# One expert stage of a mixture-of-experts tower: TensorE's program written out for all 64 experts in place of a loop over four

### What does this kernel compute?

```python
# T = 16384 tokens of width 128, E = 64 experts, F = 512, top 2 of 64
h = token_conv(x)                       # a gather of table rows
h = h + gated_attention(layernorm(h))
x = h_norm + attention(layernorm(h_norm))   # 8 heads; h_norm = layernorm(h)
x2 = layernorm(x) * ln2_g + ln2_b
gate_v, gate_i = top_k(softmax(x2 @ wr), 2)
buf[e, pos] += x2 rows sent to expert e      # C = 1024 slots an expert
h = gelu(einsum('ech,ehf->ecf', buf, w1) + b1)
y = einsum('ecf,efh->ech', h, w2) + b2
out = h_in + x + gated sum of each token's two rows of y
```

### Which lines change?

TensorE's program of the expert stage is given by `experts_in_line` in place of `experts`: 66 steps one behind the other with constants for indices and waits, and no loop. The step itself (`body`), its branches on the count and the other engines' programs stay as they are: SyncE, ScalarE and VectorE loop, GpSimd has no loop. With a constant index the waits of `after` compare with constants, or are left out where they ask for nothing.

```diff
--- before.py
+++ after.py
@@ -1310,7 +1310,7 @@
                     by_count(pe, count, later)
 
             pe.wait_ge(s.counted, 1)
-            experts(body, pe, 2, 1)
+            experts_in_line(body, pe, 2, 1)
 
         def scalar(act):
             nc.scalar.activation(s.warm[:], s.vec[:, 0:1], ACT.Gelu_apprx_tanh)
```

### What does the profiler show before the change?

How to read it: one execution, slowest core, us unless ns; L and a number is a source line. 1 busy time by engine, 2 the same in 40 slices (tenths; PEclk the granted TensorE clock), 3 DMA queues, 4 the chain that set the end, 5 groups by cost and what they waited for, 6 DMA issues and landing times.

```text
span 1348.9 us, 36031 instructions
## 1 busy us (share of the span) xinstructions
PE 1118.6 (83%) x11153; PEld 907.0 (67%) x11154; DVE 921.6 (68%) x2786; ACT 850.0 (63%) x1803; POOL 798.0 (59%) x967
## 2 busy tenths in 40 slices
PE   1999999998699999999999997346998888898600
PEld 0678888887478777777778776235787777777500
DVE  2889889887469999999999987512233333333287
ACT  1677777775488999889998996212434344344365
POOL 6878778762224777777777777733353344543433
PEclk9999999999999999999999999568999999999855
DMA  8888888770111222211221111115545555546499
GB/s 244 259 262 265 253 264 268 245 247 1 71 49 65 87 72 83 74 63 63 74 86 58 58 58 66 47 44 164 170 140 188 193 188 169 184 135 211 138 355 328
DMA packets 126168, 202.03 MB, mean 150 GB/s; under 512 B 18717, under 2 KB 89920, under 8 KB 123952
## 3 DMA queue, kind: packets, MB, share of 16 engines
q1 hardware_dynamic: 101776, 151.27, 33.2%
q0 software_dynamic: 24224, 48.72, 11.9%
HBM read 100.11 MB, written 96.01 MB: 145 GB/s over the span
## 4 chain that ended last, share of the span: by engine, by line
PE 66%; issue 9%; DMA 7%; DVE 7%; ACT 6%; POOL 2%; SPq 2%; DVEq 1%; ACTq 0%; POOLq 0%
PE c_ph L1268 7%; PE b_s L685 5%; PE b_s L700 4%; PE b_v L722 4%; ACT b_et L853 4%; PE c_pyl L1277 4%; PE a_bank L273 4%; PE a_bank L248 4%; PE a_bank L281 4%; DMA d_got<-back 3%; PE c_ph L1294 3%; PE c_py L1305 3%; PE c_py L1277 2%; PE a_bank L254 2%; PE a_bank L255 2%
## 5 line engine op out<-in xcount | busy, mean ns | idle before, releaser
L606 POOL DMA_INDIRECT slots<-b_rows,b_sidx x256 | 257.0, 1004 | 91.1 <-issue 88.1
L1339 ACT ACTIVATE c_ht<-c_ph,b 128x128 f32<-128x128 f32 x256 | 73.0, 368 | 196.4 <-PE c_ph L1294 196.4
L1419 POOL DMA_INDIRECT back<-c_yl,c_dl x97 | 94.7, 976 | 157.0 <-DVE c_yl L1373 133.5
L217 POOL DMA_INDIRECT a_emb<-in_table,ids x128 | 144.0, 1125 | 41.7 <-issue 41.1
L986 DVE TENSOR_REDUCE b_mxp<-b_s 128x16 f32<-128x2048 f32 x64 | 146.4, 2288 | 26.5 <-PE b_s L685 24.2
L853 ACT ACTIVATE b_et<-b_s 128x2048 f32<-128x2048 f32 x64 | 120.0, 1875 | 28.5 <-PE b_s L700 28.5
L628 POOL TENSOR_TENSOR b_rs<-b_ve,expo 128x12 f32<-128x12 f32 (+2 forms) x37 | 76.0, 2054 | 74.3 <-DVE b_nm L1081 73.9
L1331 ACT ACTIVATE c_htl<-c_ph,b 128x384 f32<-128x384 f32 (+3 forms) x132 | 73.6, 574 | 56.1 <-PE c_ph L1268 53.8
L1419 POOL DMA_INDIRECT back<-c_y,c_d x64 | 62.7, 980 | 67.3 <-DVE c_y L1389 53.2
L1268 PE MATMUL c_ph<-c_xtl,w 128*128 128x384 f32 (+3 forms) x264 | 90.8, 495 | 14.1 <-DVE c_xtl L1364 14.1
L1294 PE MATMUL c_ph<-c_xt,w 128*128 128x128 f32 x512 | 73.8, 289 | 25.5 <-issue 21.2
(11 more groups left out here) (172 smaller groups left out, 3069.6 us busy)
## 6 DMA issues: line engine op xcount, KB each, us to landing
w<-in_w SPq DMA_DIRECT2D x64, 576.0 KB, 4.5
slots<-a_zrow SPq DMA_DIRECT2D x64, 528.0 KB, 5.1
back<-b_zeros SPq DMA_DIRECT2D x16, 1024.0 KB
d_got<-back SPq DMA_DIRECT2D x32, 512.0 KB, 5.7
attended<-b_xa SPq DMA_DIRECT2D x32, 256.0 KB, 2.0
c_xs<-attended SPq DMA_DIRECT2D x64, 128.0 KB
out<-d_res POOLq DMA_DIRECT2D x32, 256.0 KB, 5.4
a_prev<-a_emb SPq DMA_DIRECT2D x32, 224.0 KB
```

The lines of the kernel that those rows point to most:

```text
L217: nc.gpsimd.indirect_dma_start(emb[e % AHEAD][:, t, :], None, ins["table"], bass.IndirectOffsetOnAxis(ap=ids[:, e * G + t:e * G + t + 1], ...
L606: nc_g.indirect_dma_start(ins["slots"], bass.IndirectOffsetOnAxis(ap=sidx[:, 2 * (z * G + t) + kk:2 * (z * G + t) + kk + 1], axis=0), rows ...
L1419: nc.gpsimd.indirect_dma_start(ins["back"], bass.IndirectOffsetOnAxis(ap=index, axis=0), rows, None, bounds_check=2 * TOKENS - 1, oob_is_e ...
```

### What were the times without the change?

| what | us |
|---|---|
| median of three runs | 1347.73 (1346.85 to 1354.85) |
| profiled execution: its own time / its span | 1350.57 / 1348.9 |
| TensorE busy over the span | 1118.6 (83%) |
| TensorE's first and last start in the expert stage's first product (L1294) | 893.8 and 1267.5 |
| TensorE busy in 950 to 1000 of the span | 48.14 of 50 |
| TensorE busy in 1050 to 1100 | 42.29 of 50 |
| TensorE idle ahead of L1294 from 880 on, put down to "issue" | 21.2, 13 times |
| TensorE idle ahead of L1268, waiting for VectorE's `c_xtl` | 14.1, 20 times |

### Faster or slower?

Slower: a run takes 4.9% more time than it did.

The kernel with TensorE's expert steps written out takes 1413.72 us (median of four runs, 1413.36 to 1416.14), against 1347.29 for the kernel before beside it: a ratio of 1.049, 95% interval 1.046 to 1.052, so 66 us slower.

A forecast was written before the change was run, and what follows sets the result against it. TensorE was taken to bound the expert stage. Some 30 light steps at 1.7 us more made 51 us, less some 6 us of loop entry and turn: 1347.7 + 45 = 1393 us, 1350 to 1432 in 8 of 10 cases.

The forecast's parts named there:

- The direction: Whole kernel with TensorE's expert steps written out: slower, with a chance of 0.7 for slower by over 1%.
- the main mechanism: TensorE's expert stage: the loop is resident; the written-out program is fetched at about one 16 KB packet a step, skipped branches included.
- The size of a light step: TensorE's light expert steps, written out: from about 2.5 us, with their present waits, to about 4.2, so 1.7 us more each.
- the 4.2 us a step: Loop's first turn in the old trace: five light steps took 20.8 us, two at half clock behind long idle times.
- the number of steps: Expert stage: some 45 of 64 experts light, about 13 of these behind a heavy one, so some 30 steps pay.
- The nine packets: Instruction queue q8 in the loop's first turn: 9 packets while five light steps ran, 922.76 to 943.57.
- Steps with one or two further tiles: Expert steps between light and long: no term in the sum, so 0 us; only some 30 light steps were to pay.
- The step behind a long one: Step after one with three and four more tiles (some 15 us, hiding the fetching): free too, no loss.
- The gain put against it: Ahead of the first product: some 6 us taken off for loop entry and turn, idle 4.58 and 4.15 us before.
- The other side: Expert stage: fetcher runs far enough ahead over straight code, only loop's idle time goes, 1338 us; within 1% had 0.2.

### Why was the prediction nearly right, and where it fell short?

**The direction, the main mechanism and the range held.** The prediction said that a loop of four steps stays resident, that the written-out program fetches every step with its skipped branches, and that light steps (experts with a single tile of rows) pay for it; it gave 1393 us, 1350 to 1432, and 1413.7 was measured, from 1347.3 before. It foretold a loss of 45 us (1393 - 1347.7), and 66 came.

**The main cause.** TensorE's code is delivered by a DMA queue of its own, in packets of 16.4 KB. With the loop, 82 packets were fetched in the whole kernel, and none while the loop turned from 945 to 1255 us. With the steps written out it was 149. Where TensorE waits for them the packets come about every 4 us, and a step needs 1.2 of them, while a light step (an expert with a single tile of rows) holds only 2 us of work. That it is the code's volume, and not the jumps or the straight form, was shown with all further tiles left out: written out with all its skipped blocks the kernel took 1260.0 us, with one small block to skip 1152.8, with none 1148.6, and with the loop 1161.7. On the full work, two copies of the longest block that never run, put into each step of the old loop, took the kernel from 1350.1 to 1734.5 us.

**The size of a light step was right.** The prediction took 1.7 us more for a light step that stands behind another short one, from the 4.2 us a step that the first turn of the loop had shown. Counted from start to start of the first products, and past the first eight steps, 28 such steps went from 69.8 to 118.1 us: 1.7 each, 48 in all, against 30 steps and 51 us foretold. That the number of steps came out so near was partly luck: 45 light experts less 13 behind a long step were taken, and there are 43 less 8. Of these 35, six lie in the first eight steps, which paid before already, and one is the last. The nine packets that it put beside the five steps from 922.76 to 943.57 lie in 890 to 945, in which nine steps begin; those five steps had six. A packet a step comes out of nine and nine as well, and 1.2 were measured.

**Steps with one or two further tiles were left out of the sum.** The prediction let only steps of a single tile pay. But four to six microseconds more of work don't cover the fetch either: the five steps with one further tile went from 30.4 to 39.9 us, and the four with two from 31.6 to 37.3, which is 15 us more. This is the largest term missed.

**The step behind a long one wasn't free.** Long steps are those with three and four more tiles, seven in all. The prediction let them hide the fetching for themselves and for the step behind them. Seven light steps behind a long one went from 13.8 to 19.0 us, 5 us in all, where nothing was foretold. The long steps themselves took 174.2 us in place of 177.6 (eleven of them, 15.8 us each), so they did hide their own fetch.

**The gain put against it did not come.** 6 us were taken off for the loop's entry and its first turn back, 4.58 and 4.15 us of idle time in the old trace. The entry's gap is still there after the change, 4.16 us long: it was code met for the first time, not the loop. The first eight steps took 49.8 us before and 49.4 after. Together, in the order light steps behind short ones, light steps behind long ones, one further tile, two, long steps and the first eight: 48.3 + 5.2 + 9.5 + 5.7 - 3.4 - 0.4 = 65 us, as the first product of the last expert shows (373.0 us behind that of the first expert before, 438.0 after). Some 3 us more came behind it, before the last expert's second product: 3.2 us of idle time in place of 0.5.

**The clock took its part.** 25 of the 68 us by which the stage grew are not waiting: the same matmuls were busy for 352.7 us in place of 327.3. Behind each idle time of over 4 us they ran at half clock (eight of them in 2.05 us in place of 1.06), and behind some of 2 to 3 us too, as eight in 2.05 us behind 2.06 us of idling at 938.49; the mean granted clock of the stage fell from 0.98 to 0.90. The prediction had this in its 4.2 us a step, since the first turn of the loop held two such stretches.

**The other side.** The strongest way to a faster kernel, at 1338 us, was that the fetch runs far enough ahead in straight code and only the loop's idle time goes. In a small program the written-out form did win: with every further tile left out and their code gone from it too, it was 13 us faster than a loop that still carried that code. It didn't hold here, where each step carries blocks that most steps skip.

**The pages beside it.** The Trainium skill, in "Runtime: NRT & Kernel Launch", section "Instruction fetch mechanics", says that an engine's instructions come in 16 KiB blocks, by a DMA queue that its sequencer drives, and that prefetch is sequential. The trace agrees, with 16.4 KB a packet and the queue's packets growing with skipped code. The same section calls the cost of crossing a block mostly hidden and takes unrolling to be preferable where possible. Here the measurement decides otherwise: where a step is shorter than its fetch the cost is in the open, 66 us in this change with the clock's part. The section gives TensorE 128 KiB for its instructions. The runs agree with that as a bound: the 67 packets more for the 56 steps that no longer came from a resident loop make 1.2 packets a step. By this estimate four steps are about 79 KB and eight about 157 KB; a loop of four fetched nothing from 945 to 1255 us, and a loop of eight brought 85 packets over the stage, where the loop of four brought 10.

**Left open.** Why a packet takes about 4 us when TensorE waits for it: with all further tiles left out and all their code in place, the queue's share (1.8% of 16 engines over 288 us, 77 packets) gives a transfer of 1.1 us. The packets' own times in that trace narrow it down. The idle times of over 1.5 us end 2.9 us (median of 30) behind the start of the last packet, and the next packet starts 0.9 us (median) after TensorE has gone on. So most of the 4 us lies neither in the transfer nor in the work; what fills the some 2 us between the end of a transfer and the next matmul isn't shown, and no run changed the traffic of the other queues. Nor was it isolated what the loop of four paid in the 13 us that the written-out form saved when every further tile was left out.

### What carries over to other kernels?

Before a loop is unrolled on an engine, compare the time of its shortest step with the time to fetch all of its code, branches that it skips included; the instruction queue in the old trace tells whether the loop is resident, and the loop's first turn shows what a step costs that is not. If it is resident, unroll only where the steps outlast their fetch, or first shrink the code that stands in its way, and don't grow the loop past what stays: eight steps a turn cost more (1430.9 us) than no loop at all (1413.7). For an idle time with no releaser, at a place where code is new, suspect a fetch first, and look whether the instruction queue brings packets there.

### What did the runs show of the hardware?

Code that never runs isn't free: two copies of the longest block in each step, never entered, cost 384 us over 64 steps. A loop too long to stay resident was worse than straight code, with idle times of 6.1 to 8.3 us at three of its turn backs against at most 4.9 in the straight program; in the loop with the added copies the longest was 13.4 us. And a stall on code can cost twice: behind every idle time of over 4 us in the written-out program, five in all, TensorE came back at half clock, with eight matmuls in 2.05 us in place of 1.06.
